# Transformer block with self and cross attention on eight cores: an earlier overwrite of the value operand, and a new order of GpSimd's work in the self steps

### What does this kernel compute?

```
h = ln(x, g1, be1);  x = attn(h, h, Wq1, Wk1, Wv1, Wo1, bo1) + x          # self: 256 queries, 256 keys
h = ln(x, g2, be2);  x = attn(h, context, Wq2, Wk2, Wv2, Wo2, bo2) + x    # cross: 1601 keys of width 96
h = ln(x, g3, be3);  y = h @ Wp + bp;  a, gate = split(y)
x = a * gelu(gate) @ W2 + b2 + x
# x (16, 256, 128) float32, 16 heads of 64; attn = softmax(q k^T / 8) v, then Wo
```

### What was edited?

ScalarE's high part of the value operand waits for `av_done` of one less, that is for one value product less. GpSimd's seven splits of the first context move from steps 1, 2, 3, 5, 6, 7, 9 to steps 3 to 9, and from the middle to the end of the step. The reciprocal deviation (`norm_factor`) moves from the end of its step to a place right behind the staging of weights and the write-back.

```diff
-        SPLIT = [1 + i * 4 // 3 for i in range(f2.G)]
+        SPLIT = [TURNED + i for i in range(f2.G)]
...
             def v_high(f, s):

                 act.wait_ge(f.v_ps, s + 1)
-                act.wait_ge(f.av_done, s + 2)
+                act.wait_ge(f.av_done, s + 1)
...
                 if p == 2 and b >= 1:
                     write_back(f, b - 1, 1 - par)
+                if normed_in(s):
+                    norm_factor(*normed_in(s))
                 if s == PREP2 + 1:
                     stage_q(f2, 0)
                     start_sum(f2, 0, 0)
                 if p == TURNED and b + 1 < NB:
                     start_sum(f, b + 1, 1 - par)
-                if s in SPLIT:
-                    split_context(f2, 0, SPLIT.index(s))
                 if s in POOL_LOW:
                     p_low(f, s)
                 if s >= 2:
@@
                 if s == TURNED + 5:
                     pool.wait_ge(f.add_done, s + 3)
                     max_rows_on()
-                if normed_in(s):
-                    norm_factor(*normed_in(s))
+                if s in SPLIT:
+                    split_context(f2, 0, SPLIT.index(s))
```

### What does the profiler show before the change?

How to read it: one execution, slowest core, us unless ns; L and a number is a source line. 1 busy time by engine, 2 the same in 40 slices (tenths; PEclk the granted TensorE clock), 3 DMA queues, 4 the chain that set the end, 5 groups by cost and what they waited for, 6 DMA issues and landing times.

```text
span 511.9 us, 7871 instructions; the slowest of 8 cores (507.1 to 511.9 us)
## 1 busy us (share of the span) xinstructions
PE 485.1 (95%) x2800; PEld 397.1 (78%) x2800; DVE 373.2 (73%) x645; ACT 314.0 (61%) x461; POOL 143.8 (28%) x207
## 2 busy tenths in 40 slices
PE   7768888878999999999999999999999999999997
PEld 7667877767778777778778787778778787877776
DVE  3654776667797777878787777879887787878454
ACT  3544666654466666665666666666766566566673
POOL 3457745645350213030312104013011101000101
PEclk9995999999999999999999999999999999999999
DMA  7950004010000000000000000000000000000000
GB/s 163 191 94 1 1 1 97 12 52 3 0 1 0 2 0 1 0 2 0 2 0 1 0 1 1 2 1 1 0 1 0 2 1 0 1 1 0 1 1 22
DMA packets 10066, 8.47 MB, mean 17 GB/s; under 512 B 5868, under 2 KB 9068, under 8 KB 10028
## 3 DMA queue, kind: packets, MB, share of 16 engines
q1 hardware_dynamic: 9596, 7.83, 7.8%
q10 hardware_dynamic: 432, 0.14, 0.1%
HBM read 7.71 MB, written 0.26 MB: 16 GB/s over the span
## 4 chain that ended last, share of the span: by engine, by line
PE 85%; issue 4%; SPq 3%; DMA 3%; DVE 2%; POOL 1%; ACT 1%; POOLq 0%; DVEq 0%; ACTq 0%
PE psS L392 10%; PE psO L500 9%; PE psO L507 9%; PE psO L502 9%; PE psB L465 5%; PE psB L463 5%; PE psB L462 5%; PE psA L465 5%; PE psA L463 5%; PE psA L462 5%; PE psB L531 3%; DMA c_in<-in_ctxN 3%; PE psM L531 3%; PE psA L426 2%; PE psO L484 1%
## 5 line engine op out<-in xcount | busy, mean ns | idle before, releaser
L974 DVE TENSOR_REDUCE mx<-psS 128x1 f32<-128x402 f32 x256 | 137.5, 568 | 46.1 <-PE psS L392 45.7
L1016 DVE TENSOR_TENSOR PL<-Pf,PH 128x1024 fp32r<-128x1024 f32 (+1 forms) x123 | 148.9, 1211 | 19.7 <-ACT PH L835 18.2
L1417 POOL TENSOR_TENSOR xacc<-osum,xacc 128x256 f32<-128x256 f32 x30 | 30.1, 1002 | 278.2 <-ACT osum L821 160.6
L833 ACT ACTIVATE Pf<-psB 128x1024 f32<-128x1024 f32 (+1 forms) x56 | 53.9, 963 | 54.8 <-PE psB L465 54.4
L500 PE MATMUL psO<-PH,cvH 128*97 128x512 f32 (+1 forms) x208 | 85.8, 413 | 0.5 <-ACT osb L842 0.5
L833 ACT ACTIVATE Pf<-psA 128x1024 f32<-128x1024 f32 (+1 forms) x56 | 54.0, 964 | 52.1 <-PE psA L465 51.9
L502 PE MATMUL psO<-PH,cvL 128*96 128x512 f32 (+1 forms) x208 | 81.8, 393 | 0.0
L392 PE MATMUL psS<-cTH,qH 96*128 96x402 f32 x256 | 74.7, 352 | 3.1 <-issue 2.7
L507 PE MATMUL psO<-PL,cvH 128*97 128x512 f32 (+1 forms) x208 | 66.6, 395 | 0.0
L392 PEld LDWEIGHTS psS<-cTH,qH 96*128 96x128 f32 x256 | 47.9, 189 | 18.3 <-issue 4.2
L835 ACT ACTIVATE PH<-psA 128x1024 fp32r<-128x1024 f32 (+1 forms) x56 | 53.6, 957 | 0.0
(11 more groups left out here) (181 smaller groups left out, 845.9 us busy)
## 6 DMA issues: line engine op xcount, KB each, us to landing
cT_in<-in_ctxT SPq DMA_DIRECT2D x2, 600.4 KB
c_in<-in_ctxN SPq DMA_DIRECT2D x2, 576.0 KB
wvo<-in_wo SPq DMA_DIRECT2D x1, 512.0 KB, 12.9
raw_b<-in_wqT SPq DMA_DIRECT2D x2, 256.0 KB, 9.3
raw_a<-in_wo SPq DMA_DIRECT2D x2, 256.0 KB, 6.3
wqk<-in_wp SPq DMA_DIRECT2D x1, 512.0 KB, 4.6
wqk<-in_wq SPq DMA_DIRECT2D x1, 384.0 KB, 6.8
wqk<-in_wk SPq DMA_DIRECT2D x1, 384.0 KB, 9.7
```

The source lines that it names most:

```text
L833: nc.scalar.activation(Pf[b][0:rows, 0:w], src, ACT.Exp).then_inc(f.exp_done, 1)
L974: nc.vector.tensor_reduce(mx[:, f.chunks[c][0], i:i + 1], psS[:, c % 2 * BANK:c % 2 * BANK + SW], AX.X, ALU.max).then_inc(f.s_used, 1)
L1016: nc.vector.tensor_tensor(PL[b][0:rows, 0:w], Pf[b][0:rows, 0:w], f32(PH[b][0:rows, 0:w]), ALU.subtract).then_inc(f.pl_rdy, 1)
```

### What were the times without the change?

| | |
|---|---|
| median of 3 runs | 512.57 us |
| span of the profiled execution, slowest core (core 0) | 511.9 us, clock 0.990 |
| spans of cores 1, 2, 3 | 511.7, 507.8, 507.7 us |
| spans of cores 4, 5, 6, 7 | 507.4, 507.7, 507.1, 509.5 us |
| TensorE busy | 485.1 us (95%) |
| VectorE busy | 373.2 us (73%) |
| ScalarE busy | 314.0 us (61%) |
| GpSimd busy | 143.8 us (28%) |

### What was expected?

The prediction took TensorE to pace the self part, nearly without gaps except at fixed waits. Its sum: 512.6 - 4.5 (stall and clock) - 10.5 (value waits) - 1 (small gaps) + 1.5 (step 10) = 498.1 us; range 494 to 503.

### What happened to the run time?

The edit saved 3.2% of the run time.

The changed kernel took 495.57 us (median of 4 runs, 494.4 to 495.77) against 511.86 us for the kernel before: ratio 0.9675, 95% interval 0.9643 to 0.9706. The time lies in the predicted range and 2.5 us under the predicted value. One run each of the kernel before, of the shorter wait alone and of GpSimd's new order alone came 16 to 50 us longer, with the cores of one die at a lower clock; the medians further down leave these out, and with them they would be 512.32, 499.77 and 511.52 us.

What follows compares the result with a forecast made beforehand.

Steps and rivals of the forecast that it cites:

- the value operand's wait: Self steps, ScalarE's eviction: waits one product too many; lowered, starts about 1.4 us earlier, saving about 10 us on every core.
- the count of the gaps: TensorE, self steps: idles 8.3 us ahead of weight products, 2.7 us ahead of early score products; 10.5 us counted as gain.
- small gaps in the first steps: TensorE, steps 1 to 3: small gaps go, counted as 1 us of gain.
- The stall on the context load: GpSimd's 9.90 us stall goes, with TensorE's 3.53 us idle and half clock; 4.5 us on the slowest core.
- cores 3 and 5 hardly had it: Cores 3 and 5 hardly had the context-load stall yet took 507.7 us; slowest core gains only some 4 to 5.
- The deviation first: Step 10: GpSimd's 2.37 us low part now waits for the deviation, and TensorE's value products wait about 1.5 us.
- its way to the slower side: Value waits stay through another late wait, step 10's stall reaches 3 us and halves the clock; about 516 us, slower 0.02.

### Why the prediction held, and which of its terms were off

**Main cause: the value operand's wait.** The prediction said that TensorE's gap of 1.04 us ahead of each product of weights for the cross part came from ScalarE. ScalarE waited for one value product more than the three buffers need before it made the high part of the value operand. That was right. With the shorter wait alone the kernel took 499.25 us against 512.14, which is 12.9 of the 16.5 us between the kernel before and the changed one on that chip (495.65 us). The regular self steps fell from 6.8 to 5.7 us, and no wait ahead of those weight products was left (8.3 us before). Beside GpSimd's new order the same wait was worth more: with the new order alone the kernel took 511.49 us, and the shorter wait took 15.8 us off that.

**The step that failed there: the count of the gaps.** The prediction took 10.5 us for the gaps that the waits showed (8.3 us ahead of the weight products, 2.7 us ahead of early score products) and 1 us for small gaps in the first steps, 11.5 us together. On core 3, where TensorE waited just 0.3 us for the late normalization with either wait, the shorter wait alone took the span from 507.7 to 491.0 us. Steps 1 to 10 gave 10.7 us of it, little more than the 8.3 us and the 1 us that the prediction had there. Steps 12 to 14 gave 6.1 us, of which the gaps of 1.04 us ahead of the early score products make at most 2.1. The rest is what the late eviction had pushed back behind it in ScalarE's queue. In step 13 that had been the first query of the cross attention: TensorE had waited 1.25 us for its low part ahead of the row maxima, and on half of the cores the clock had been halved behind it. The chain on core 3 before, first ScalarE's value operand and query, then VectorE's low part and TensorE:

```profile
100.75 0.38 ACT L791 ACTIVATE vst<-psS 128x256 fp32r<-128x256 f32 x1 [2.18 <-PE psO L484]
...
101.50 0.59 ACT L785 ACTIVATE qH<-psS 96x512 fp32r<-96x512 f32 x1
...
102.26 0.68 DVE L961 TENSOR_TENSOR qL<-psS,qH 96x512 fp32r<-96x512 f32 x1
...
103.04 0.50 PE L413 MATMUL psS<-qH 64*128 64x256 f32 x4 [1.25 <-DVE qL L961]
```

And the window behind it, 105.2 to 108.6 us (busy of PE, PEld, DVE, ACT, POOL, then the clock):

```profile
105.20:108.60 3.40, 3.40 (x19) 3.40 (x18) 0.77 (x3) 0.36 (x2) 2.63 (x2) 0.51 0.00 0
```

With the shorter wait step 13 took 5.65 us on every core; before, 8.4 us on four cores and 10.0 us on the other four. Step 12 lost 1.2 us as well, where TensorE had waited 0.33 us for the transposed operand that ScalarE makes behind the value operand, and 0.27 us for the row maxima behind that. In the total of waits the wait of step 13 stood as one line of 1.2 us beside one of 8.3 and was passed over.

**The stall on the context load: mechanism right, size too small.** GpSimd waited 9.90 us for the load in step 1, the deviation and the normalization came late, TensorE idled 3.53 us and then ran ten microseconds at half clock. The prediction gave 4.5 us for its removal, since two cores hardly had it. GpSimd's new order alone gave 0.7 us, within the noise (511.49 against 512.14): it took the stall away (steps 3 and 4 fell from 21.0 to 15.1 us on core 0), but the stall that it made itself in step 11 cost 1.7 to 3.3 us on every core. An estimate of the slowest core without that new stall, from the spans and the lengths of step 11, is 506.8 us, against 510.3 us in the kernel before (median over its runs on that chip) and 511.9 us in its profile. That is a gain of 3.5 to 5.1 us, so by this estimate the 4.5 us were about right for the slower steps of before. Beside the shorter wait they were too few: with the short wait and the later splits, but the deviation in its old order behind the low part, the kernel took 492.04 us, 7.2 us under the short wait alone (499.25). With shorter steps TensorE reaches the late normalization earlier and waits longer: core 5, where it had waited 0.33 us before, then waited 3.08 us and took 9.59 and 9.28 us for steps 3 and 4 in place of 6.88 and 7.93. What failed is the step from "cores 3 and 5 hardly had it" to a gain of some 4 to 5 us on the slowest core: it took the stall of each core from the slower steps of before, and did not ask what the stall would be once the other half of the change had made them shorter.

**The deviation first: foreseen, but sized at less than half.** The prediction said that the low part of step 10 would wait for the deviation and hold TensorE up for 1.5 us. The stall was 1.98 us, and the half clock behind it cost another 1.5 us on the cores that had it. With the deviation put back behind the low part the kernel took 492.04 us in place of 495.65, so the term was 3.6 us. The prediction had priced a halved clock only in its way to the slower side, where it was to last ten microseconds; it lasted about three.

**The sum.** The gaps were worth 12.9 us in place of 11.5, the stall with its clock 7.2 in place of 4.5, and the place of the deviation cost 3.6 in place of 1.5. Two gains and one cost were all sized too small, and that they partly cancelled is luck: the cost was missed by 2.1 us, the gains by 4.1 us together, and the forecast of 498.1 us came out 2.5 us above the 495.6 measured.

### What carries over to other kernels?

- Count what a wait on a rotating buffer really needs: three buffers allow the overwrite one product earlier than two. When ScalarE's releaser in the timeline is an instruction that does not make its input, ask whether that wait is wanted. The gain is more than the visible gap, because what stands behind it in the same queue moves too.
- On an engine that works in order, put nothing that waits for a late input ahead of work that is ready. Here 0.7 us of deviation with 3.28 us of waiting before it held up a low part that could have filled that time; the order alone was worth 3.6 us.
- Before you judge two changes apart, look for a stall that one of them hides, and for a cost that one of them brings along. Alone GpSimd's order gave 0.7 us, within the noise; beside the shorter wait it gave 3.6 us, and 7.2 us once the deviation stood behind the low part again.

### What did the runs show of the hardware?

**The clock falls after short gaps too.** An idle time of TensorE of 1.98 us was followed by about 3 us at a granted clock of 0.50 on seven of eight cores, and one of 1.25 us by about 3.4 us at 0.51 on core 3 before, with 2 us of work at the full clock in between; after 3.53 us it was some ten microseconds. The same gap on another core or in another run was followed by none: step 11 of the changed kernel took 7.6 us on some cores and 9.2 us on others. The gap of 1.04 us in each of steps 5 to 10 of the kernel before was followed by none on any of the eight cores (clock 1.00 in each of these steps). "TensorE: Matmul & The Clock Gate" of the Trainium skill says, in "What's actually happening", that the clock has just two levels and falls to the lower one when the array has been idle; the levels here, 0.50 and 1.00, agree.

**VectorE's normalization waits for GpSimd's instruction to end.** The normalization of line 1067 on core 0 after began at 77.50, while GpSimd's low part ran from 76.90 to 79.25:

```profile
77.50 2.52 DVE L1067 TENSOR_SCALAR xn<-x_all,mv,rstd 128x128 f32<-128x128 f32 x2
```

With the deviation put back, where GpSimd had only short work at that time, the same two instructions took 1.07 us:

```profile
77.01 1.07 DVE L1067 TENSOR_SCALAR xn<-x_all,mv,rstd 128x128 f32<-128x128 f32 x2
```

VectorE's first instruction of the pair ended at 79.33, just behind GpSimd's low part (79.25), and its second at 80.02, just behind the addition that follows the low part (79.94). "SBUF — State Buffer" of the Trainium skill says in "SBUF: two separate sides" that the two engines share a pair of ports as an exclusive lock, held for a whole instruction, where VectorE's instruction is of a kind that uses that pair; these rows agree with it. It wasn't tried apart what this delay added to step 11, since TensorE was waiting for GpSimd at the same time.
